# Transformer block: four places for the parts of q and k, two for y, and a halved scratch

## The edit

`parts` gets four places along its second dimension, one for each block of a sequence, so a block waits for the DMAs of the same block of the sequence before. `y_raw` gets two places, used in turn.

```diff
--- before.py
+++ after.py
@@ -175,13 +175,13 @@
         xT_lo = sb("xT_lo", [P, CC, T], F32R)
         x2T_hi = sb("x2T_hi", [P, CC, T], F32R)
         x2T_lo = sb("x2T_lo", [P, CC, T], F32R)
-        parts = sb("parts", [P, 2, 3, T], BF16)
+        parts = sb("parts", [P, 4, 3, T], BF16)
         qk_rest = sb("qk_rest", [P, T], F32)
         q_aug = sb("q_aug", [P, 2, H, T], BF16)
         k_aug = sb("k_aug", [P, 2, H, T], BF16)
         v_aug = sb("v_aug", [P, 2, NT, H, 2 * D], F32)
         prob = sb("prob", [P, UNITS, T], F32)
-        y_raw = sb("y_raw", [P, T], F32)
+        y_raw = sb("y_raw", [P, 2, T], F32)
         yT = sb("yT", [P, CC, T], F32)
         denom = sb("denom", [4 * 16, P], F32)
         inv_denom = sb("inv_denom", [P, T], F32)
@@ -309,7 +309,7 @@
                 wait_alone(sp, st_mm, 40, b - 2, 40)
                 for k, part in enumerate(given):
                     dst = aug[ALIBI_ROWS + k:ALIBI_ROWS + PART_ROWS:TERMS, par, h0:h0 + 8, :]
-                    sp.dma_start(dst.rearrange("p h t -> p (h t)"), parts[:, n % 2, part, :]).then_inc(aug_in[n], 16)
+                    sp.dma_start(dst.rearrange("p h t -> p (h t)"), parts[:, n, part, :]).then_inc(aug_in[n], 16)
 
             def iteration(t, par):
                 for slot in range(SLOTS):
@@ -336,8 +336,8 @@
                             wait_alone(sp, pr_mm, 2, b - 1, 2)
                             wait_alone(sp, inv_w, 32, b - 1, 16 + 16 * (g // 2))
                             rows = slice(64 * (g % 2), 64 * (g % 2) + 64)
-                            sp.dma_start(yT[rows, g // 2, :], y_raw[0:127:2, :]).then_inc(y_in[g], 16)
-                            sp.dma_start(denom[16 * g:16 * g + 16, :], y_raw[1:128:32, :]).then_inc(y_in[g], 16)
+                            sp.dma_start(yT[rows, g // 2, :], y_raw[0:127:2, g % 2, :]).then_inc(y_in[g], 16)
+                            sp.dma_start(denom[16 * g:16 * g + 16, :], y_raw[1:128:32, g % 2, :]).then_inc(y_in[g], 16)
                     if slot in INV_OUT_SLOT:
                         c = INV_OUT_SLOT[slot]
                         b = t - c
@@ -417,8 +417,8 @@
 
             def qk_low(b, n):
                 pool.wait_ge(qk_mid, upto(b, 4, n + 1))
-                wait(pool, aug_in[(n - 2) % 4], 96, b if n >= 2 else b - 1, 96)
-                pool.tensor_tensor(parts[:, n % 2, 2, :], qk_rest[:], parts[:, n % 2, 1, :],
+                wait(pool, aug_in[n], 96, b - 1, 96)
+                pool.tensor_tensor(parts[:, n, 2, :], qk_rest[:], parts[:, n, 1, :],
                                    ALU.subtract).then_inc(qk_lo, 1)
 
             def hidden_low(b, n):
@@ -520,12 +520,12 @@
                         split_high(xT_hi[:, n, :], front_bank[:], xt_mm, xt_hi, 2, b, n)
                     if slot in QK_SLOT and present(b):
                         n = QK_SLOT[slot]
-                        wait(act, aug_in[(n - 2) % 4], 96, b if n >= 2 else b - 1, 96)
-                        split_high(parts[:, n % 2, 0, :], front_bank[:], qk_mm, qk_hi, 4, b, n)
+                        wait(act, aug_in[n], 96, b - 1, 96)
+                        split_high(parts[:, n, 0, :], front_bank[:], qk_mm, qk_hi, 4, b, n)
                     if slot - 1 in QK_SLOT and present(b):
                         n = QK_SLOT[slot - 1]
                         act.wait_ge(qk_r, upto(b, 4, n + 1))
-                        act.copy(parts[:, n % 2, 1, :], qk_rest[:]).then_inc(qk_mid, 1)
+                        act.copy(parts[:, n, 1, :], qk_rest[:]).then_inc(qk_mid, 1)
                     if slot in V_SLOT and present(b):
                         n = V_SLOT[slot]
                         act.wait_ge(v_mm, upto(b, 2, n + 1))
@@ -539,8 +539,8 @@
                         g %= 4
                         if present(b):
                             act.wait_ge(pv_mm, upto(b, 12, 3 * g + 3))
-                            wait(act, y_in[(g - 1) % 4], 32, b if g else b - 1, 32)
-                            act.copy(y_raw[:], pv_bank[:]).then_inc(y_ev, 1)
+                            wait(act, y_in[(g - 2) % 4], 32, b if g >= 2 else b - 1, 32)
+                            act.copy(y_raw[:, g % 2, :], pv_bank[:]).then_inc(y_ev, 1)
                     b = t - 1
                     if slot in X2T_SLOT and present(b):
                         n = X2T_SLOT[slot]
@@ -640,7 +640,7 @@
                         n = QK_SLOT[slot - 1]
                         dve.wait_ge(qk_hi, upto(b, 4, n + 1))
                         wait(dve, qk_lo, 4, b, n) if n else wait(dve, qk_lo, 4, b - 1, 4)
-                        dve.tensor_tensor(qk_rest[:], front_bank[:], parts[:, n % 2, 0, :],
+                        dve.tensor_tensor(qk_rest[:], front_bank[:], parts[:, n, 0, :],
                                           ALU.subtract).then_inc(qk_r, 1)
                     b = t - 1
                     if slot - 1 in PROJ_SLOT and present(b):
@@ -1042,7 +1042,7 @@
         "x": x, "table": L0_tok_weight, "w_attn": L0_attn_W_attn, "w_proj": L0_attn_W_proj, "w1": L0_ffn_W1,
         "b1": L0_ffn_b1, "w2": L0_ffn_W2, "b2": L0_ffn_b2, "q_const": q_const, "k_const": k_const,
     }
-    nc = bacc.Bacc("TRN2", target_bir_lowering=False, num_devices=1)
+    nc = bacc.Bacc("TRN2", target_bir_lowering=False, num_devices=1, dynamic_dma_scratch_size=8192)
     arrays, args = {}, []
     for name, a in given.items():
         a = np.ascontiguousarray(a)
```

## What the kernel has to compute

```python
h = take(tok_weight, x)                               # gather of rows
h = h + attn(layernorm(h), W_attn, W_proj)            # causal softmax attention with a linear bias per head
h = h + (relu(layernorm(h) @ q(W1).T + b1) @ q(W2).T + b2)   # q(): weights rounded to -1, 0, 1
```

## The kernel as it stood

| | |
|---|---|
| time, median of 3 runs (range) | 2267.3 us (2263.5 to 2271.9) |
| the profiled execution's own time | 2262.15 us |
| its span in the trace, mean granted clock | 2260.4 us, 0.962 |
| PE busy | 2031.3 us (90%) |
| DVE busy | 1679.5 us (74%) |
| ACT busy | 1359.5 us (60%) |
| POOL busy | 1326.8 us (59%) |
| chain of waits: PE | 73% of the span |
| chain of waits: DVE, issue, DMA | 6%, 6%, 5% |
| chain of waits: SP's issue, ACT, ACT's issue | 3%, 3%, 3% |
| chain of waits, line: DMA q_aug<-parts | 2% |
| chain of waits, line: SPq L312 (issue of the spread) | 2% |

### Profiler output for the unedited kernel

How to read it: one execution, slowest core, us unless ns; L and a number is a source line. 1 busy time by engine, 2 the same in 40 slices (tenths; PEclk the granted TensorE clock), 3 DMA queues, 4 the chain that set the end, 5 groups by cost and what they waited for, 6 DMA issues and landing times.

```text
span 2260.4 us, 60487 instructions
## 1 busy us (share of the span) xinstructions
PE 2031.3 (90%) x16562; PEld 1439.2 (64%) x16562; DVE 1679.5 (74%) x5864; ACT 1359.5 (60%) x2625; POOL 1326.8 (59%) x2187
## 2 busy tenths in 40 slices
PE   2789998999989999999989999999999999999986
PEld 2446666666666666666667666666666666666655
DVE  5578787877777787777777778777777778777751
ACT  0356665666666566666656666565666656666663
POOL 2246665556666565665656666565566655566553
PEclk6799999999999999999999999999999999999998
DMA  3233333223333223333322333332233332233310
GB/s 94 71 92 93 93 106 95 82 72 99 84 104 102 79 79 89 92 95 104 97 73 77 91 93 106 100 90 74 83 93 94 106 93 83 68 92 94 94 40 27
DMA packets 196073, 197.22 MB, mean 87 GB/s; under 512 B 49818, under 2 KB 170778, under 8 KB 195610
## 3 DMA queue, kind: packets, MB, share of 16 engines
q1 hardware_dynamic: 177236, 174.24, 26.9%
q0 software_dynamic: 6144, 16.79, 2.8%
q10 hardware_dynamic: 12288, 1.60, 0.4%
HBM read 37.85 MB, written 17.83 MB: 25 GB/s over the span
## 4 chain that ended last, share of the span: by engine, by line
PE 73%; DVE 6%; issue 6%; DMA 5%; SPq 3%; ACT 3%; ACTq 3%; POOL 1%; DVEq 0%; POOLq 0%
PE pv_bank L867 12%; PE st_bank L826 11%; PE ffn_bank L935 11%; PE acc_bank L955 10%; PE s_bank L849 10%; PE front_bank L884 6%; PE front_bank L894 4%; PE acc_bank L908 3%; ACTq L493 2%; DMA q_aug<-parts 2%; SPq L312 2%; PE ffn_bank L908 2%; PE front_bank L875 2%; DMA q_aug<-m_parts 2%; DVE s_bank L583 1%
## 5 line engine op out<-in xcount | busy, mean ns | idle before, releaser
L583 DVE CUSTOM_DVE_ANT_0 s_bank<-s_bank,mask 128x512 f32<-128x512 f32 (+3 forms) x2048 | 964.2, 510 | 240.3 <-PE s_bank L849 237.0
L505 ACT ACTIVATE prob<-st_bank 128x512 f32<-128x512 f32 x1280 | 737.0, 598 | 478.5 <-PE st_bank L826 323.6
L415 POOL TENSOR_SCALAR_AFFINE_SELECT prob<-prob 128x256 f32<-128x256 f32 (+1 forms) x1280 | 463.4, 371 | 637.1 <-ACT prob L505 629.6
L849 PE MATMUL s_bank<-k_aug,q_aug 102*128 102x512 bf16 (+3 forms) x2048 | 498.2, 305 | 69.9 <-DVE row_max L583 67.3
L826 PE MATMUL st_bank<-q_aug,k_aug 112*128 112x128 bf16 (+3 forms) x3584 | 512.1, 248 | 52.2 <-issue 22.0
L826 PEld LDWEIGHTS st_bank<-q_aug,k_aug 112*128 112x128 bf16 (+1 forms) x3584 | 243.2, 99 | 257.9 <-ACT prob L505 109.7
L428 POOL TENSOR_TENSOR h_lo<-h_full,h_hi 128x512 fp32r<-128x512 f32 x256 | 328.2, 1282 | 124.6 <-ACT h_hi L561 121.7
L867 PE MATMUL pv_bank<-prob,v_aug 128*32 128x512 f32 (+3 forms) x4096 | 358.4, 445 | 0.2 <-POOL prob L415 0.2
L935 PE MATMUL ffn_bank<-x2T_hi,w1T 128*128 128x256 f32 x1024 | 286.4, 312 | 37.8 <-ACT h_full L557 18.9
L583 DVE DVE_READ_ACCUMULATOR2_ANT row_max<- 128x1 f32 x2048 | 283.4, 138 | 0.7
L849 PEld LDWEIGHTS s_bank<-k_aug,q_aug 102*128 102x128 bf16 x2048 | 184.0, 99 | 130.4 <-DVE row_max L583 94.5
(11 more groups left out here) (111 smaller groups left out, 2928.9 us busy)
## 6 DMA issues: line engine op xcount, KB each, us to landing
q_aug<-parts SPq DMA_DIRECT2D x384, 128.0 KB, 2.4
k_aug<-parts SPq DMA_DIRECT2D x384, 128.0 KB, 2.5
res<-emb SPq DMA_DIRECT2D x32, 512.0 KB, 4.7
yT<-y_raw SPq DMA_DIRECT2D x128, 128.0 KB
inv_denom<-inv_scratch SPq DMA_DIRECT2D x64, 256.0 KB
out<-res SPq DMA_DIRECT2D x32, 512.0 KB, 3.0
q_aug<-m_parts ACTq DMA_DIRECT2D x384, 4.0 KB, 1.8
emb<-table,ids POOLq DMA_INDIRECT x128
```

The source lines that it names most:

```text
L415: pool.affine_select(out=v, in_=v, compare_op=ALU.is_ge, fill=0.0, base=0, pattern=pat, channel_multiplier=-1).then_inc(zero_done, 1)
L505: act.activation(prob[:, m, :], st_bank[n % 2][:], ACT.Exp).then_inc(exp_done, 1)
L583: ins = dve.tensor_tensor_reduce(bank_cols, bank_cols, mask[:, T - w:T], 1.0, MASKED, ALU.add, ALU.max, row_max[:, g % 2, GH * h + qb:GH * ...
L849: ins = pe.matmul(s_bank[n % 2][:, col:col + w], q_aug[0:K_SCORES, bp, GH * g + h, qb * P:qb * P + P], k_aug[0:K_SCORES, bp, GH * g + h, 0 ...
```

## A guess before measuring

PE was taken to bound the kernel, holding most of the chain of waits. The sum was 2267 - 20 = 2247 us, with a range of 2224 to 2270 us.

## Measured

Change in run time: -0.71%.

The changed kernel takes 2249.12 us (median of 8 runs, 2247.49 to 2261.54); the kernel before, run beside it, 2266.61 us (8 runs, 2260.09 to 2271.90). The ratio is 0.9929, with a 95% interval of 0.9912 to 0.9946: faster by 16.1 us, between 12 and 20 us (the two medians by themselves differ by 17.5 us). The profiled execution of the changed kernel took 2251.64 us.

A forecast was written before the change was run, and what follows sets the result against it.

The forecast's parts named there:

- Where the wait lies: ACT's cast of block 2 waits for block 0's q spread, delaying the hidden-input copy and PE's first hidden-layer matmuls: 41.2 us.
- Its price, 20 us, not 41: Before the hidden layer, removing ACT's 41.2 us wait was claimed to bring back only 20 us of time.
- What PE keeps: PE was claimed to keep the 20 us, because the rest of the period is almost all PE.
- part of the gap for the second layer norm and for ACT's DMA issues: Part of PE's gap before the hidden layer was put down to work beside the spread; no separate size given.
- two views of the gap: PE's idle time before the first hidden-layer matmuls: 18.8 us, or 26.1 us seen from its weight loads.
- y and the scratch bring nothing: Two places for y bring nothing, as its copy waits for PE; the halved scratch was named only as a slowdown risk.
- The feared stall of POOL behind a smaller scratch: POOL's gathers wait for earlier ones, holding up prob's masking: 144 us less the 20, some 2390 us; little chance.
- gathers that stand slots apart: Reason for giving POOL's stall little chance: gathers, landing a median 4.7 us after issue, stand slots apart.

## Afterwards

### Why the prediction was right

The kernel became faster because ACT no longer waits, at the cast of block 2 of q and k, for the six DMAs that spread block 0. With the places, the second y and the halved scratch all kept but these waits of ACT and POOL put back as they were, the kernel took 2266.35 us against 2265.1 us for the kernel before, run beside it, and 2249.12 us for the whole change. (The blocks are numbered 0 to 3 in their order; with two places block 2 takes the place of block 0.) The granted clock does not explain the difference: in the ten executions of the kernel with the halved scratch as its only change it was 0.971 on average, at 2264.87 us, and in the eight of the changed kernel 0.971 too.

Point by point:

- **Where the wait lies.** The prediction said that ACT's wait for the spread holds up the copy of the transposed hidden input behind it, and through DVE the first matmuls of the hidden layer. Right: ACT's wait of 41.2 us is gone, PE's idle time before those matmuls fell from 18.8 to 0.3 us, and the two come back together (46.7 and 24.0 us) when the wait is put back.
- **Its price, 20 us, not 41.** Right: 16.1 us were measured (12 to 20). The loss from ACT to PE can be followed. The wait was 41.2 / 32 = 1.29 us a sequence. Measured from the start of the first addition of the output projection, the copy of the hidden input starts 9.46 us later where it was 10.39 us (means of 32 sequences), so 0.93 us of it arrive there. At PE 18.5 / 32 = 0.58 us arrive. Most of the rest is no gain because ACT waits for PE instead: without the wait for the DMA it meets a wait for PE's matmuls more often, before the cast of block 2 (14.7 us in 15 sequences, where it was 5.4 us in 5) and before the copy of the hidden input (21.4 us, where it was 19.7); together that is 11.0 of the 11.4 us (41.2 - 32 x 0.93) that do not reach the copy. From the copy to PE the rest fades because PE has other matmuls to do: it stood idle there in 19 sequences, while ACT waited in 27. That last step is read from the counts and was not tested by itself.
- **What PE keeps.** The prediction let PE keep all 20 us. This is the term that was too large. Averaged over the three profiles in which block 2 waits (the kernel before, that with the halved scratch alone, that with the old waits put back) and the three in which it is free (the changed kernel, that with one place for y, that in which block 3 alone waits again), PE's idle time before the hidden layer behind DVE falls from 21.0 to 0.5 us. Against that PE's wait for the spread into k_aug at the first score rises from 0.4 to 4.0 us, its wait at the hidden layer for ACT's relu from 19.1 to 21.0 us, and gaps there for which the profile shows no releaser from 0 to 1.9 us: 20.5 - 3.6 - 1.9 - 1.9 = 13.1 us. The spans of these profiles differ by 19.8 us on average, more than the timed 16.1 us, as single executions scatter. Another 5.7 us of that is PE's busy time, which falls from 2030.8 to 2025.1 us for the same 16562 matmuls, spread over many lines; its cause is open, and 1 us is not assigned. The prediction had kept back part of the gap for the second layer norm and for ACT's DMA issues. That was not needed, for the gap closed almost wholly; what PE met again elsewhere was not in the sum. The 20 us, an estimate between two views of the gap, came as near as they did partly by luck.
- **The new wait.** SP begins these DMAs only after the output projection, and issues the moves of y, the spread of block 0 and that of block 1 one after another; the first score of the next sequence needs both spreads. The change does not touch that queue. So what PE gains at the hidden layer it partly meets again at that score, as the chain of the changed kernel shows in this stretch:

```profile
1165.80 1.74 PE ffn_bank L908 x8
...
1167.73 0.50 SPq L339
...
1173.29 0.55 SPq L312
...
1175.83 1.68 SPq L312
1177.54 3.83 DMA k_aug<-parts
1181.37 0.23 issue
1181.60 0.39 PE s_bank L849
```

  From the end of the output projection to the score it is 14 us, a chain of SP's issues and landings that PE fills with other work. PE idles only the last 0.26 us of it in this sequence; the whole wait is 5.1 us in 4 sequences.
- **y and the scratch bring nothing.** Right: with one place for y the time is 2250.07 us, and with the halved scratch as the only change 2264.87 us. The feared stall of POOL behind a smaller scratch did not come; the gathers land after a median of 4.9 us where it was 4.7 us. The reason that the prediction gave, gathers that stand slots apart, is weaker than it sounds: with the halved scratch alone 67 of the 96 distances between gathers of one sequence are below 4.7 us, so the next one is often issued before the last has landed.

The Trainium skill, page "Perfetto Trace Analysis", section "Optimization Strategy", says that the same gap coming back again and again on the engine that should be full can mean that there is no room for the next tile. The trace of the kernel before agrees: the gap before the hidden layer came 19 times in 32 sequences, and it closed with two more places. The page does not say which of two such waits pays: block 2's did, while with block 3 alone waiting again, 14.1 us in all, the kernel took 2248.54 us, no longer than the changed one.

### What to carry to other kernels

Price a wait for a buffer by the idle time of the engine that sets the end, at the point where the delay reaches it, and not by the length of the wait on the engine that shows it: here 41.2 us on ACT were worth 16, and 14.1 us at the next block nothing that could be seen. Before adding places, look at what else the freed engine stands behind (here PE's matmuls of the same block), and which later consumer of the same DMA queue will meet the time that was gained. Where several things are changed at once, putting back the waits alone, with all the memory kept, separates the order of the work from where the tiles lie.

### What the runs showed of the hardware

A single pair of profiles cannot size a change like this. The profiled pair differs by 10.6 us in span, the timed medians by 17.5 us, and 3.3 us of the 10.6 lie ahead of the loop: the first cast of the parts starts at 62.3 us before and at 59.0 us after. That start goes with PE's granted clock just ahead of it, from 55 to 60 us (view by stretch; columns: stretch, us, busy us of PE, its weight loads, DVE, ACT, POOL with instructions, granted clock, DMA share, GB/s). The kernel before:

```profile
55.00:60.00 5.00, 3.64 (x14) 3.25 (x15) 0.00 (x0) 1.21 (x2) 0.00 (x0) 0.50 0.00 0
```

The changed kernel:

```profile
55.00:60.00 5.00, 3.25 (x18) 2.41 (x18) 0.40 (x1) 1.19 (x2) 0.00 (x0) 1.00 0.01 3
```

0.50 is the lower of the clock's two levels, 1.2 GHz, and 1.00 the upper, 2.4 GHz. It does not go with the change: the kernel with one place for y and four for the parts has 0.50 there and its first cast at 61.5 us, yet it is as fast as the changed one; the kernel with the halved scratch alone has 1.00 and 59.4 us and is as slow as the one before. Nor does it go with the clock of the first 50 us, which was 0.67 in the kernel before, 0.97 in the changed one and 0.68 in the kernel in which block 3 alone waits again, whose first cast starts at 59.2 us.
